# A vision-transformer tower on one core: small products at full size with zero rows, a norm's mean taken out of the weights and its deviation put into the query root

## The chip, the cores and the metric

The kernel runs on one core of one Trainium2 chip. Its time is the device time of one execution of the whole program, in microseconds (us), and the figure for a kernel is the median of its runs. Five engines work beside each other and are named as the profile names them: PE (TensorE, matrix products; PEld is its weight load), DVE (VectorE), ACT (ScalarE), POOL (GpSimd) and SP, which issues transfers.

## The reference, cut to what matters

Thirty-two images of 256 x 256 become 256 tokens of 256 numbers each by a three-level Haar transform and back; a class token is put in front, so T = 257. Then

```python
h = h + _L0_attn_ref(_layernorm(h, axis=-1), L0_attn_wq, L0_attn_wk, L0_attn_wv, L0_attn_wo, ...)
h = h + _L0_ffn_ref(_layernorm(h, axis=-1), L0_ffn_weight, L0_ffn_weight_scale, L0_ffn_bias)
h = h + _L1_attn_ref(_layernorm(h, axis=-1), L1_attn_w_qkv, L1_attn_w_proj, L1_attn_b_proj, ...)
h = h + _L1_ffn_ref(_layernorm(h, axis=-1), L1_ffn_w_gate, L1_ffn_w1, ..., L1_ffn_expert_bias)
```

The parts that the change touches read as follows.

```python
def _layernorm(x, axis=-1, eps=1e-05):
    m = jnp.mean(x, axis=axis, keepdims=True)
    v = jnp.var(x, axis=axis, keepdims=True)
    return (x - m) / jnp.sqrt(v + eps)
...
def _rmsnorm(x, w, eps=EPS):                      # _L0_attn_ref
    var = jnp.mean(x * x, axis=-1, keepdims=True)
    return x * jax.lax.rsqrt(var + eps) * w
xq = _rmsnorm(x @ wq.T, q_norm_w)                 # 1024 wide, 16 heads of 64
xk = _rmsnorm(x @ wk.T, k_norm_w)                 # 256 wide, 4 heads
xv = x @ wv.T
...
amax = jnp.max(jnp.abs(x), axis=-1, keepdims=True)   # _L0_ffn_ref
x_scale = jnp.maximum(amax, 1e-12) / FP8_MAX
qinput = (x / x_scale).astype(FP8)
```

The first attention has a causal window of 128 with a linear bias. The second has 16 heads of 16 numbers, each query and key with a layernorm of its own, then rotary positions and an unmasked softmax over 257 keys. The last block is a shared feed-forward network plus two routed experts of eight.

## The kernel before, in words

Everything lies with the 256 features on the partitions in two halves (C = 2) and the 257 tokens along the free axis. Where tokens must be on the partitions they come in three tiles of 86, 86 and 85.

Each image passes six stages. **token** makes the Haar coefficients. **first** turns them round (`rec` transposed into `h0`, L728), makes the layernorm `n0` (mean product, `cena`, squares, variance product, a Newton root on DVE, the root spread over all rows by a product with the identity, L1447 for `xna`), the projections for q, k and v, the root of the RMS norm (`qks`), and a rough score product in bf16 whose row maxima (`mtok`, "rough0") become the softmax's shift. **att0** is the 16-head attention. **middle** holds norm `n1`, the fp8 product, norm `n2`, the second attention's projections and its per-head norm (`root`, `expand`), rotary positions (`rotate`), products for the last token (`qlast`, `klast`) and a second set of rough maxima ("rough1", L1609). **att1** is the 257 x 257 attention and its projection. **last** holds norm `n3`, the gate and the shared network. After all images a tail does the routing.

The stages of several images run at the same time. Each engine's program is a weave written by hand: a stage is cut into stretches, and the strings `ORDER_0` (att0 of image i, middle of i-1, last of i-2, token of i+1) and `ORDER_1` (att1 of i-1, first of i+1) say letter by letter whose stretch comes next on every engine. One pass through both is a round; 29 rounds have all the stages. Engines wait for each other by counted semaphores, and an engine runs its queue strictly in order, so a wait on PE stops all that is behind it.

All products go through one helper (L681; in the changed kernel L687), so the rows tell them apart by their tiles. Of a product with a contraction of 64, only half of the array's rows are in use. rough0 issues its products in pairs, rows 0 to 63 and rows 64 to 127, into two banks; rough1 takes one head at a time on 64 rows, with `t_qkb` as both operands. Products onto 16 rows (`mtok`, `collect`, the last token) give only 16 columns of weights, and `spread`, `expand` and `vlast` contract over 16 or 32 rows.

## Time and profile before

| | |
|---|---|
| runs, us | 5163.71, 5167.16, 5164.55; median 5164.55 |
| the profiled execution, us | 5130.8 |
| its span, us | 5129.0 |
| granted clock of PE, mean over the span | 0.917 |
| busy, share of the span | PE 88%, PEld 59%, DVE 50%, ACT 31%, POOL 15% |
| moved by DMA | 33.04 MB |

The span is the time from the first to the last recorded instruction. A busy share is a sum over the whole span; it doesn't say which engine is waited for at a given place. The granted clock is a share of full speed: 1.00 is 2.4 GHz and 0.50 is 1.2 GHz, and short stretches show either the one or the other.

### The profile page before, as it was taken

What the parts mean: (1) busy time and instruction counts of PE and PEld (TensorE: products, weight loads), DVE (VectorE), ACT (ScalarE), POOL (GpSimd) and SP (SyncE); (2) the same over time, 40 slices, a digit from 0 to 9 for tenths busy, and PEclk for the clock granted to TensorE, in tenths of its full rate; (3) what the DMA queues carried; (4) which work ended last, traced back from release to release, by engine and by line L of the source; (5) the groups of instructions that cost most, each with busy time, mean ns of one, the idle gap of its engine ahead of it and who ended that gap; (6) DMA issues with size and microseconds to landing.
All of it is one profiled execution on the core that took longest, in us unless ns stands there. A gap on an engine that the chain in (4) does not pass through costs nothing.

```text
span 5129.0 us, 94519 instructions
## 1 busy us (share of the span) xinstructions
PE 4511.7 (88%) x34597; PEld 3038.4 (59%) x34597; DVE 2565.6 (50%) x7614; ACT 1589.8 (31%) x3425; POOL 756.4 (15%) x1764
## 2 busy tenths in 40 slices
PE   4799999999999999999999999999999999999737
PEld 2556666666556666666666666566666656665425
DVE  3355545545554554455545545555554455555342
ACT  1233332333333223333332333333223333332101
POOL 2111111101111111111111101111111111110000
PEclk8799999999999999999999999999999999999766
DMA  1000000000000000000000000000000000000000
GB/s 65 3 3 5 5 5 5 5 3 5 3 5 5 5 5 3 5 3 5 5 5 5 5 3 5 3 5 5 5 5 3 5 3 5 3 3 3 3 29 1
DMA packets 19319, 33.04 MB, mean 6 GB/s; under 512 B 3306, under 2 KB 12912, under 8 KB 18336
## 3 DMA queue, kind: packets, MB, share of 16 engines
q1 hardware_dynamic: 10528, 19.19, 1.2%
q10 hardware_dynamic: 8448, 8.42, 0.6%
q8 instruction: 320, 5.24, 0.4%
q14 instruction: 23, 0.19, 0.0%
HBM read 19.11 MB, written 8.50 MB: 5 GB/s over the span
## 4 chain that ended last, share of the span: by engine, by line
PE 70%; DVE 17%; issue 6%; ACT 6%; ACTq 1%; DMA 0%; SPq 0%; DVEq 0%; POOL 0%; POOLq 0%
PE PS L681 69%; DVE t_mtok L1504 3%; DVE t_mtok L1609 3%; ACT t_h L1187 1%; ACT t_att L1228 1%; DVE t_cena L1439 1%; ACT t_qk L1198 1%; DVE t_u L1575 1%; PE PS L728 1%; ACT t_qk L1199 1%; DVE t_qk L1496 1%; DVE t_smalla L1427 1%; ACT t_att L1294 1%; DVE t_y L1514 1%; DVE t_rsum L1520 1%
## 5 line engine op out<-in xcount | busy, mean ns | idle before, releaser
L1228 ACT ACTIVATE t_att<-PS 86x470 f32<-86x470 f32 x512 | 280.4, 554 | 441.0 <-PE PS L681 440.3
L681 PE MATMUL PS<-t_qr,t_km 64*128 64x256 f32 x2048 | 333.3, 417 | 24.0 <-ACT t_att L1294 22.3
L1504 DVE TENSOR_REDUCE t_mtok<-PS 86x2 f32<-86x172 f32 (+2 forms) x768 | 309.3, 465 | 80.8 <-PE PS L681 80.8
L1609 DVE TENSOR_REDUCE t_mtok<-PS 128x2 f32<-128x512 f32 x512 | 327.6, 684 | 25.9 <-PE PS L681 23.9
L613 POOL TENSOR_TENSOR t_sq<-t_sq 128x258 f32<-128x258 f32 x256 | 173.2, 677 | 1087.5 <-ACT t_sq L1200 1080.2
L1294 ACT ACTIVATE t_att<-PS 128x1024 f32<-128x1024 f32 x256 | 261.6, 1022 | 200.4 <-PE PS L681 199.7
L681 PE MATMUL PS<-t_att,t_vx 86*64 86x214 f32 (+2 forms) x3072 | 304.8, 340 | 1.9 <-ACT t_att L1228 1.9
L681 PEld LDWEIGHTS PS<-t_qk 64*86 64x86 f32 x3072 | 236.3, 165 | 114.0 <-issue 93.4
L681 PE MATMUL PS<-t_qkb 64*128 64x256 bf16 (+3 forms) x2560 | 243.0, 261 | 66.5 <-DVE t_mtok L1609 58.7
L681 PE MATMUL PS<-t_y,t_wo 128*128 128x257 f32 x1024 | 295.8, 412 | 0.0
L681 PE MATMUL PS<-t_qk 64*86 64x214 f32 (+2 forms) x3072 | 295.0, 329 | 0.0
L681 PEld LDWEIGHTS PS<-t_att,t_vx 86*64 86x64 f32 x3072 | 222.1, 154 | 99.7 <-issue 54.3
L1426 DVE TENSOR_SCALAR t_qks<-PS 86x6 f32<-86x6 f32 x32 | 5.1, 160 | 548.9 <-PE PS L681 548.9
L671 POOL PARTITION_ALL_REDUCE t_u<-t_xnb x32 | 63.3, 1979 | 1330.8 <-DVE t_xnb L1447 1330.8
L681 PEld LDWEIGHTS PS<-t_qkb 64*86 64x86 bf16 (+2 forms) x2560 | 92.7, 108 | 271.4 <-issue 190.5
L681 PE MATMUL PS<-t_xna,t_wq 128*128 128x257 f32 x1024 | 243.8, 392 | 1.6 <-DVE t_xna L1447 1.6
L627 POOL TENSOR_SCALAR t_rec<-t_avg,t_w 128x8 f32<-128x8 f32 x32 | 10.3, 321 | 1522.4 <-DVE t_w L1481 1522.4
L681 PEld LDWEIGHTS PS<-t_qr,t_km 64*128 64x128 f32 x2048 | 160.8, 192 | 105.9 <-ACT t_att L1294 43.3
L681 PEld LDWEIGHTS PS<-t_xna,t_wq 128*128 128x128 f32 x1024 | 192.6, 193 | 47.8 <-issue 19.5
L681 PE MATMUL PS<-t_h,t_ones 128*128 128x257 f32 x512 | 139.6, 405 | 91.3 <-DVE t_h L1654 44.8
L681 PEld LDWEIGHTS PS<-t_y,t_wo 128*128 128x128 f32 x1024 | 178.0, 193 | 62.6 <-issue 27.7
L1273 ACT ACTIVATE t_shift<-PS 16x256 bf16<-16x256 f32 x64 | 23.9, 373 | 609.4 <-PE PS L681 608.6
(305 smaller groups left out, 8939.2 us busy)
## 6 DMA issues: line engine op xcount, KB each, us to landing
t_img<-in_x SPq DMA_DIRECT2D x32, 256.0 KB, 2.6
out_tokens<-t_osb ACTq DMA_DIRECT2D x32, 172.0 KB
out_tokens<-t_osb ACTq DMA_DIRECT2D x32, 85.0 KB
t_wq<-in_wq SPq DMA_DIRECT2D x1, 1024.0 KB
t_wo<-in_wo SPq DMA_DIRECT2D x1, 1024.0 KB
t_wq<-in_ew SPq DMA_DIRECT2D x1, 1024.0 KB, 6.9
t_wo<-in_ew SPq DMA_DIRECT2D x1, 1024.0 KB, 9.0
t_ew<-in_ew SPq DMA_DIRECT2D x1, 1024.0 KB, 12.1
```

The lines of the kernel that those rows point to most:

```text
L613: add = G.tensor_tensor(into, into, sq[:, n, :], op=ALU.add)
L671: pool.partition_all_reduce(amax, n1.xn[:, :, :], P, ABSMAX).then_inc(absmax_done.sem, 1)
L681: return pe.matmul(o, l, r, start=start, stop=stop, skip_group_check=loose)
L728: m = pe.transpose(PS[0:64, 5 + r // 4, (r % 4) * P:(r % 4 + 1) * P], rec[:, 168 + 64 * r:168 + 64 * (r + 1)], ident[:, :])
L1187: cp = A(dst, src, ACT.Copy)
L1198: A(qk[0:64, 8 + g, 0:T], src, ACT.Copy)
L1199: A(qk[64:P, 8 + g, 0:T], src, ACT.Copy)
L1228: A(pr0[:, h % 6, :], PS[0:TT, h % 2, 0:W0], ACT.Exp).then_inc(probs0.sem, 1)
L1294: A(pr1[:, 2 * n % 8:2 * n % 8 + 2, :, :], PS[:, 0:2, :].rearrange("p b (t n) -> p b t n", t=2), ACT.Exp).then_inc(probs1.sem, 1)
L1427: ch.step(V.tensor_scalar(y.bitcast(I32), v.bitcast(I32), -0.5, 1597463007.0, ALU.mult, ALU.add))
L1504: m = V.tensor_reduce(mtok[0:TT, t, 2 * j:2 * j + 2], PS[0:TT, b:b + 2, kc:kc + kn], axis=AX_X, op=ALU.max)
L1609: V.tensor_reduce(mtok1[:, :, h:h + 1], PS[:, 4 + h % 2, :].rearrange("p (t n) -> p t n", t=2), axis=AX_X, op=ALU.max).then_inc(rowmax1.se ...
```

## The change

- **The weave.** Both strings are new, and `first` has 30 stretches in place of 34.
- **n0.** Once, ahead of the loop, each column mean over the 256 input features is taken off `wq0`, `wk0` and `wv0` (8 products, 4 DVE subtractions). The projections then read `h0` itself. Mean, centred values and squares are still made, for the variance alone. Variance plus 1e-5 goes into the root on `qks`, which has 9 columns in place of 6; v is scaled when ACT copies it out. The product that spread n0's root and the multiply for `xna` are gone.
- **n1.** The maximum over the features (POOL) is taken of the centred values while DVE makes the root; the maximum and its reciprocal are then each multiplied by the root.
- **Full size.** `rec` is turned by 4 transposes of 128 columns in place of 8 of 64, and ACT copies it out in 8 pieces in place of 4. rough0 and rough1 contract over 128 rows, with zeros in the rows of the other heads. rough1's keys are made per head by ACT, 16 of them; they were 8 DVE instructions (L1594). `mtok`, `mtok1`, `qlast`, `klast`, `identb` (now `identw`), `collect` and `spread` are filled with zeros up to 128 columns or rows, and `expand` contracts over 96 rows. `vlast` goes from one product over 16 rows to four over 128.
- **Waits.** The counted register `roots_due` is replaced by a semaphore for each root.

```diff
-STRETCHES = {"token": 20, "first": 34, "att0": 44, "middle": 45, "att1": 40, "last": 14}
+STRETCHES = {"token": 20, "first": 30, "att0": 44, "middle": 45, "att1": 40, "last": 14}
...
-                wait_next(pool, n_ln, n1.done)
-                pool.partition_all_reduce(amax, n1.xn[:, :, :], P, ABSMAX).then_inc(absmax_done.sem, 1)
+                wait_next(pool, n_ln, n1.centred)
+                pool.partition_all_reduce(amax, n1.cen[:, :, :], P, ABSMAX).then_inc(absmax_done.sem, 1)
...
+            for b, w in enumerate(centred):
+                for c in range(C):
+                    m = mm(PS[:, b, 0:w.shape[2]], ones256[:, :], w[:, c, :], c == 0, c == C - 1)
+                m.then_inc(weight_means, 1)
+            pe.wait_ge(weights_centred, len(centred))
...
-                for r in range(8):
-                    m = pe.transpose(PS[0:64, 5 + r // 4, (r % 4) * P:(r % 4 + 1) * P],
-                                     rec[:, 168 + 64 * r:168 + 64 * (r + 1)], ident[:, :])
+                for r in range(4):
+                    m = pe.transpose(PS[:, 5, r * P:(r + 1) * P], rec[:, 168 + P * r:168 + P * (r + 1)], ident[:, :])
...
-                        m = mm(PS[:, 4 + n % 3, 0:T], w[:, c, j * P:(j + 1) * P], n0.xn[:, c, :],
+                        m = mm(PS[:, 4 + n % 3, 0:T], w[:, c, j * P:(j + 1) * P], h0[:, c, :],
                                c == 0, c == C - 1)
...
-                            m = mm(PS[0:tn, ROUGH[j % 2] + r, kc:kc + kn], qkb[64 * r:64 * r + 64, j, t0:t0 + tn],
-                                   qkb[64 * r:64 * r + 64, 8 + j // 2, k0:k0 + kn], False, t == 2)
+                            m = mm(PS[0:tn, ROUGH[j % 2] + r, kc:kc + kn], qkb[:, j, t0:t0 + tn],
+                                   qkb[:, 8 + 4 * r + j // 2, k0:k0 + kn], False, t == 2)
...
-                    rows = slice(64 * (h % 2), 64 * (h % 2) + 64)
                     for t in range(2):
-                        m = mm(PS[:, 4 + h % 2, 256 * t:256 * t + 256], q1b[rows, h // 8, t * P:(t + 1) * P],
-                               kmb[rows, h // 2 % 4, :])
+                        m = mm(PS[:, 4 + h % 2, 256 * t:256 * t + 256], q1b[:, h // 8, t * P:(t + 1) * P],
+                               kmb[:, h % 4, :])
...
-                A(qkb[:, 8:12, :], qk[:, 8:12, 0:T], ACT.Copy).then_inc(qk0_bf16.sem, 1)
+                for r0, n in ((0, 8), (64, 12)):
+                    A(qkb[r0:r0 + 64, n:n + 4, :], qk[r0:r0 + 64, 8:12, 0:T], ACT.Copy).then_inc(qk0_bf16.sem, 1)
...
+                    A(kmb[:, h % 4, :], qr[:, 2 + h // 8, 0:256], ACT.Copy, scale=headmask[:, h // 8, h:h + 1])\
+                        .then_inc(kmb_ready.sem, 1)
...
+                ch.step(V.tensor_scalar(var, PS[0:TT, 7, 6:9], 1e-5, None, ALU.add))
+                ch.step(V.scalar_tensor_tensor(qks[:, 1, 0:6].rearrange(pairs, b=2),
+                                               var.unsqueeze(2).broadcast_to([TT, 3, 2]), 1e-6,
+                                               PS[0:TT, 7, 0:6].rearrange(pairs, b=2), ALU.mult, ALU.add))
+                newton(ch, *[qks[:, k, :] for k in range(4)], qk0_root)
```

What the new weave does is best seen in the order of an engine's rows. A row is a line of the code, the operation, the tile written and those read, the output's shape, and how many such follow each other; `ISA` and `REGISTER_ALU` are waits and counting. Three places follow.

PE in the loop, where `first` gets its projections under way (`t_smalla` is n0's root, `t_xna` its normalised values, `t_h` the tokens, `t_km` and `t_att` att1's). Before:

```order
L681 MATMUL PS<-t_ones,t_csqa 86x1 x6
L681 MATMUL PS<-t_qr,t_km 128x256 x2
L681 MATMUL PS<-t_shift,t_identh 128x256 x2
L681 MATMUL PS<-t_qr,t_km 128x256 x2
L681 MATMUL PS<-t_shift,t_identh 128x256 x2
L681 MATMUL PS<-t_att,t_v1x 32x256 x4
L681 MATMUL PS<-t_pqlast,t_v1x 32x1 x4
L681 MATMUL PS<-t_att,t_v1x 32x256 x4
L681 MATMUL PS<-t_pqlast,t_v1x 32x1 x4
L681 MATMUL PS<-t_pklast,t_vlast 128x257
L681 MATMUL PS<-t_ident,t_smalla 128x86 x2
L681 MATMUL PS<-t_ident,t_smalla 128x85
```

The same place after the change:

```order
L687 MATMUL PS<-t_shift,t_identh 128x256 x2
L687 MATMUL PS<-t_h,t_ones 128x257 x2
L687 MATMUL PS<-t_h,t_wq 128x257 x2
L1024 REGISTER_ALU
L687 MATMUL PS<-t_qr,t_km 128x256 x2
L687 MATMUL PS<-t_shift,t_identh 128x256 x2
L687 MATMUL PS<-t_qr,t_km 128x256 x2
L687 MATMUL PS<-t_shift,t_identh 128x256 x2
L687 MATMUL PS<-t_h,t_wq 128x257 x4
```

The first projection now stands right behind the mean product; the variance product comes behind the sixth, and no root is spread.

PE from the spreading of the RMS root (`t_qks`) to the first rough product (`t_posq`, `t_qkb`). Before:

```order
L681 MATMUL PS<-t_ident,t_qks 128x86 x2
L681 MATMUL PS<-t_ident,t_qks 128x85
L681 MATMUL PS<-t_qr,t_km 128x256 x2
L681 MATMUL PS<-t_shift,t_identh 128x256 x2
L681 MATMUL PS<-t_qr,t_km 128x256 x2
L681 MATMUL PS<-t_shift,t_identh 128x256 x2
L681 MATMUL PS<-t_att,t_v1x 32x256 x4
L681 MATMUL PS<-t_pqlast,t_v1x 32x1 x4
L681 MATMUL PS<-t_att,t_v1x 32x256 x4
L681 MATMUL PS<-t_pqlast,t_v1x 32x1 x4
L681 MATMUL PS<-t_pklast,t_vlast 128x257
L681 MATMUL PS<-t_qr,t_km 128x256 x2
```

After the change, the end of the same place:

```order
L687 MATMUL PS<-t_shift,t_identh 128x256 x2
L687 MATMUL PS<-t_att,t_v1x 32x256 x4
L687 MATMUL PS<-t_pqlast,t_v1x 32x1 x4
L687 MATMUL PS<-t_att,t_v1x 32x256 x4
L687 MATMUL PS<-t_pqlast,t_v1x 32x1 x4
L687 MATMUL PS<-t_pklast,t_vlast 32x257 x4
L792 ISA
L795 ISA
L687 MATMUL PS<-t_posq,t_pick 86x471 x2
L687 MATMUL PS<-t_qkb 86x86 x2
L687 MATMUL PS<-t_qkb 86x172 x2
L687 MATMUL PS<-t_qkb 85x213 x2
```

Before, a block of scores, one of contexts and another of scores lay between the root and rough0; now a block of scores and one of contexts do, and the waits for v and for the bf16 keys (L792, L795) follow.

DVE in the loop, where rough1 is reduced (`t_mtok` here is `mtok1`; `t_y` is att0's output). Before:

```order
L1609 TENSOR_REDUCE t_mtok<-PS 128x2
L1608 REGISTER_ALU
L1609 TENSOR_REDUCE t_mtok<-PS 128x2
L1513 REGISTER_ALU
L1514 TENSOR_TENSOR t_y<-t_y,PS 128x257
L1594 TENSOR_SCALAR t_qkb<-t_qr,t_pairmask 128x256
L1608 REGISTER_ALU
L1609 TENSOR_REDUCE t_mtok<-PS 128x2
```

After:

```order
L1675 TENSOR_REDUCE t_mtok<-PS 128x2
L1674 REGISTER_ALU
L1675 TENSOR_REDUCE t_mtok<-PS 128x2
L1584 REGISTER_ALU
L1585 TENSOR_TENSOR t_y<-t_y,PS 128x257
L1674 REGISTER_ALU
L1675 TENSOR_REDUCE t_mtok<-PS 128x2
```

The key instruction between the reductions is gone from DVE.

## Rows read from the trace of the kernel before

**Rows 1.** The page, part 4: the chain that ended last, by engine.

```profile
PE 70%; DVE 17%; issue 6%; ACT 6%; ACTq 1%; DMA 0%; SPq 0%; DVEq 0%; POOL 0%; POOLq 0%
```

**Rows 2.** Windows: length, busy us (x) of PE PEld DVE ACT POOL, clock, DMA, GB/s.

```profile
358.00:4660.00 4302.00, 3950.40 (x30629) 2657.34 (x30627) 2235.87 (x6753) 1417.00 (x3082) 682.19 (x1578) 0.94 0.02 5
```

**Rows 3.** The chain in order of time: start, us, what.

```profile
516.26 18.89 PE PS L681 x120
...
4659.57 18.92 PE PS L681 x120
```

**Rows 4.** Windows of the studied round at half clock.

```profile
1103.90:1114.10 10.20, 10.20 (x70) 7.42 (x69) 5.13 (x10) 1.49 (x4) 0.00 (x0) 0.50 0.01 2
1151.70:1155.10 3.40, 3.40 (x12) 1.88 (x13) 3.25 (x9) 0.61 (x2) 2.98 (x9) 0.50 0.00 0
```

**Rows 5.** Timeline of PE there: start, us, instruction, count, [idle before, releaser].

```profile
1103.42 1.17 PE L681 MATMUL PS<-t_ident,t_smalla 86*128 86x86 f32 x6 [1.52 <-DVE t_smalla L1431]
1104.53 1.83 PE L681 MATMUL PS<-t_att,t_vx 86*64 86x214 f32 x12
...
1115.31 1.02 PE L681 MATMUL PS<-t_att,t_vx 86*64 86x214 f32 x12
```

**Rows 6.** Timeline of PE in the same round: other idle times, and two products.

```profile
1129.48 0.59 PE L681 MATMUL PS<-t_posk,t_pick 128*86 128x470 bf16 x2 [0.51 <-ACT t_att L1228]
...
1166.46 0.91 PE L681 MATMUL PS<-t_qkb 64*128 64x256 bf16 x4 [0.85 <-DVE t_mtok L1609]
...
1180.06 1.03 PE L728 MATMUL PS<-t_ident,t_rec 128*64 128x128 f32 x8 [1.08 <-DVE t_h L1526]
...
1183.71 1.14 PE L681 MATMUL PS<-t_h,t_ones 128*128 128x257 f32 x4 [1.33 <-ACT t_h L1187]
...
1190.32 0.90 PE L681 MATMUL PS<-t_ident,t_smalla 86*128 86x86 f32 x6
...
1205.77 1.09 PE L681 MATMUL PS<-t_wv,t_xna 128*86 128x256 f32 x4 [0.31 <-ACT t_sq L1200]
1207.60 1.09 PE L681 MATMUL PS<-t_wv,t_xna 128*85 128x256 f32 x4 [0.74 <-ACT t_sq L1200]
...
1211.92 1.54 PE L681 MATMUL PS<-t_ident,t_qks 86*128 86x86 f32 x12 [1.10 <-DVE t_qks L1431]
...
1217.22 0.70 PE L681 MATMUL PS<-t_qr,t_km 64*128 64x256 f32 x4 [0.74 <-ACT t_att L1294]
```

**Rows 7.** Timeline of PE: 64-row bf16 products, each with the row behind it.

```profile
1163.38 0.40 PE L681 MATMUL PS<-t_qkb 64*128 64x256 bf16 x4
1163.71 1.13 PE L681 MATMUL PS<-t_y,t_wo 128*128 128x257 f32 x4
...
1219.03 0.40 PE L681 MATMUL PS<-t_qkb 64*86 64x86 bf16 x6
1219.36 0.59 PE L681 MATMUL PS<-t_posq,t_pick 128*86 128x471 bf16 x2
```

**Rows 8.** Timeline of DVE: the twelve scalings of q and k.

```profile
1213.50 4.79 DVE L1496 SCALAR_TENSOR_TENSOR t_qk<-t_qk,t_qkw,PS 128x257 f32<-128x257 f32 x12 [1.43 <-PE PS L681]
```

**Rows 9.** Groups by form, whole span: count, busy us, mean ns, idle before, releaser.

```profile
L1609 DVE TENSOR_REDUCE t_mtok<-PS 128x2 f32<-128x512 f32 x512 | 327.6, 684 | 25.9 <-PE PS L681 23.9
...
L1594 DVE TENSOR_SCALAR t_qkb<-t_qr,t_pairmask 128x256 bf16<-128x256 f32 x256 | 94.1, 378 | 0.0
...
L1187 ACT ACTIVATE t_h<-PS 64x256 f32<-64x256 f32 x128 | 79.5, 621 | 114.0 <-PE PS L728 112.9
...
L671 POOL PARTITION_ALL_REDUCE t_u<-t_xnb x32 | 63.3, 1979 | 1330.8 <-DVE t_xnb L1447 1330.8
...
L681 PEld LDWEIGHTS PS<-t_qkb 64*128 64x128 bf16 x1024 | 41.3, 95 | 173.8 <-issue 93.0 <-DVE t_mtok L1609 44.7 <-DVE t_qkb L1594 34.5
L681 PEld LDWEIGHTS PS<-t_qkb 64*86 64x86 bf16 x1024 | 40.6, 115 | 97.5 <-issue 97.5
...
L1209 ACT ACTIVATE t_qkb<-t_qk 128x1028 bf16<-128x1028 f32 x32 | 34.0, 1061 | 118.5 <-DVE t_qk L1496 118.5
```

More of the change, by code:

```diff
@@ L603, in first @@
             def first(i):
-                yield from nothing("", 2)(i)
-                yield from nothing("", 5)(i)
+                yield from nothing("", 3)(i)
                 if isinstance(i, int) and i < 2:
@@ L710, in layernorm @@
                 yield
-                pe.wait_ge(nm.done.sem, nm.done.at(i, 1))
+                if nm is not n1:
+                    pe.wait_ge(nm.done.sem, nm.done.at(i, 1))
             def token(i):
@@ L732, in first @@
                 yield
-                yield from layernorm(n0, i)
+                pe.wait_ge(n0.src_ready.sem, n0.src_ready.at(i, 1))
+                for c in range(C):
+                    m = mm(PS[:, 7, 0:T], ones256[:, :], h0[:, c, :], c == 0, c == C - 1)
+                m.then_inc(n0.mean_done.sem, 1)
+                yield
                 for n in range(10):
                     w, j = (wq0, n) if n < 8 else (wk0, n - 8)
+                    if n == 6:
+                        pe.wait_ge(n0.squared.sem, n0.squared.at(i, 1))
+                        for t in range(3):
+                            for c in range(C):
+                                mm(PS[0:TT, 7, 6 + t:7 + t], n0.csq[:, c, t * TT:(t + 1) * TT], ones256[:, 0:1],
+                                   c == 0, c == C - 1)
                     if n >= 3:
@@ L989, in context @@
                                False, loose=True)
-                    mm(PS[:, 2 + g % 2, 0:T], vlast[:, 4 * g:4 * g + 4, :], pklast[:, :], False, True,
-                       loose=True).then_inc(pv1.sem, 1)
+                    for h in heads:
+                        k = 32 * (h % 4)
+                        m = mm(PS[k:k + 32, 2 + g % 2, 0:T], vlast[:, h, :], pklast[:, :], False, True, loose=True)
+                    m.then_inc(pv1.sem, 1)
                 halves = (slice(0, 64), slice(64, P))
@@ L1267, in middle, with rough_keys @@
                 A(q1b[:, :, :], qr[:, 0:2, :], ACT.Copy).then_inc(q1b_ready.sem, 1)
+                def rough_keys(h):
+                    if h >= 4:
+                        act.wait_ge(rowmax1.sem, rowmax1.at(i, h - 3))
+                    A(kmb[:, h % 4, :], qr[:, 2 + h // 8, 0:256], ACT.Copy, scale=headmask[:, h // 8, h:h + 1])\
+                        .then_inc(kmb_ready.sem, 1)
                 yield
+                for h in range(4):
+                    rough_keys(h)
                 yield
-                yield from idle(8)
+                for h in range(4, H + 4):
+                    if h < H:
+                        rough_keys(h)
+                    if h % 2:
+                        yield
                 act.wait_ge(max1_turned.sem, max1_turned.at(i, 1))
@@ L1443, in layernorm @@
                 yield
-                root(ch, *[nm.small[:, k, :] for k in range(4)], PS[0:TT, nm.var_bank, 0:3], 1e-5, nm.root_done)
+                root(ch, i, *[nm.small[:, k, :] for k in range(4)], PS[0:TT, nm.var_bank, 0:3], 1e-5, nm.var_done,
+                     nm.root_done)
                 yield
+                if nm is n1:
+                    yield
+                    return
                 dve.wait_ge(nm.root_wide.sem, nm.root_wide.at(i, 1))
@@ L1488, in first @@
                 yield from idle(2)
-                yield from layernorm(n0, i, ch)
-                yield from idle(13)
-                root(ch, *[qks[:, k, :] for k in range(4)], PS[0:TT, 7, 0:6], 1e-6, qk0_root)
+                dve.wait_ge(n0.mean_done.sem, n0.mean_done.at(i, 1))
+                V.tensor_tensor(n0.cen[:, :, :], h0[:, :, :], over(PS[:, 7, 0:T], C), op=ALU.subtract)\
+                    .then_inc(n0.centred.sem, 1)
+                yield from idle(14)
+                dve.wait_ge(qk0_sums.sem, qk0_sums.at(i, 1))
+                var, pairs = qks[:, 1, 6:9], "p (t b) -> p t b"
+                ch.step(V.tensor_scalar(var, PS[0:TT, 7, 6:9], 1e-5, None, ALU.add))
[3 more added lines that the diff above has]
+                newton(ch, *[qks[:, k, :] for k in range(4)], qk0_root)
                 ch.end()
@@ L1818, in tables @@
     own = hd[None, None, :] == 4 * np.arange(4)[None, :, None] + k[:, None, None] // 32
-    t["collect"] = (own & (k[:, None, None] % 32 == 16)).astype(np.float32)
+    t["collect"] = np.zeros((P, 4, P), np.float32)
+    t["collect"][:, :, 0:H] = own & (k[:, None, None] % 32 == 16)
     tile_head = 8 * np.arange(4)[None, :, None] + k[None, None, :] // 16
-    t["expand"] = (np.arange(32)[:, None, None] == tile_head).astype(np.float32)
-    t["spread"] = own.transpose(2, 1, 0).astype(np.float32)
+    t["expand"] = (np.arange(96)[:, None, None] % 32 == tile_head).astype(np.float32)
+    t["tilemask"] = (np.arange(96)[:, None] // 32 == np.arange(T)[None, :] // TT).astype(np.float32)
+    t["spread"] = np.zeros((P, 4, P), np.float32)
+    t["spread"][0:H] = own.transpose(2, 1, 0)
     rot = np.zeros((P, P), np.float32)
```

178 lines of the change are left out of this document (101 added, 77 removed).

## The prediction

> **What bounds the kernel now.** I read the chain first: of what ended last, 70% is PE, 17% DVE and 6% ACT [rows 1]. PE is the bound, and the rest is PE waiting for a short step elsewhere. The windows say where: between 358 and 4660 us PE is busy for 3950 of 4302 us, 92%, so only 8% is left to win from waits; but its clock there is 0.94 and not 1.00 [rows 2]. The chain has the same long piece once a round; its first and last full appearances, 516.26 and 4659.57, are 28 rounds apart [rows 3], so a round is 147.98 us and 29 rounds are 4291 us of the span of 5129. What a round gains counts 29 times; the rest hardly matters.
>
> A clock of 0.94 out of two levels, 0.50 and 1.00, is half speed for 12% of the time: 17.8 us a round. The windows of one round find two such stretches: 10.20 us from 1103.9 in which PE is busy without a break, and 3.40 us from 1151.7 [rows 4]. What half speed costs is read from one product group at either level: the twelve `vx` products take 1.83 us at 1104.53 and 1.02 at 1115.31 [rows 5], 1.79 times as long. So 17.8 us at half clock hold what takes 9.9 at full clock, and the clock costs 7.9 us a round on average, twice what any one wait costs.
>
> What was PE doing before it fell? At 1103.42 it had been idle for 1.52 us, waiting for DVE's root of a norm [rows 5], and before that it ran one-column products (the variances) and score products on 64 rows. The second fall comes while `expand` products on 32 rows of weights alternate with waits. What it does when the clock returns is 128-row work. That is the pattern I go by: idle time together with products that leave rows of the array empty. This change removes both: rough0, rough1, `spread`, `expand`, `vlast` and the last token's products fill the rows or columns with zeros, and several waits go.
>
> By the Trainium skill ("TensorE: Matmul & The Clock Gate", Part 1) the gate follows how busy PE has been recently. The 10.20 us at half clock, busy without a break [rows 4], do not agree with busy time alone; if the rule held alone, zero rows would give nothing back (rival A).
>
> **The change part by part, at full clock, per round.**
>
> The half of the round with `first` (ORDER_1):
> - `rec`: the eight transposes take 1.03 us [rows 6]; four that move as many columns each take half. -0.5.
> - n0's root is no longer spread: the product at 1190.32 takes 0.90 [rows 6], of which some 0.1 overlaps its neighbours. -0.8.
> - Waits before the v products, 0.31 and 0.74 [rows 6]: v now has banks of its own and att1 blocks between. -1.05.
> - The wait for the RMS root, 1.10 [rows 6]: the Newton root has two more steps, some 0.4 us, but the order puts two blocks of scores and one of contexts between it and its use, about 4 us. -1.1. If that cover were gone it would be +0.4.
> - The wait of 0.74 for ACT's exponentials [rows 6]: more lies between. -0.7.
> - The mean product waits 1.33 for ACT's four copies, 0.62 each [rows 6, 9]. Eight half-sized copies: between 2.5 us (time goes by size) and 5.0 (time goes by count); a copy's fixed share suggests some 3.0. +0.4, bounds 0 to +2.5.
> - Before rough0: DVE's first four scalings must be done, at 4.79 us for twelve [rows 8] 1.6 us, then ACT copies the keys in two pieces on 64 partitions where it was one of 1.06 us on 128 [rows 9]. A copy's time goes with the columns, which are the same, so 2.1 us, and another 1.05 for the queries. That is 1.6 + 2.1 + 1.05, 4.8 us, behind the spread root; PE has a block of scores and one of contexts to cover it, which before lay between the spread root's end at 1213.46 and the idle time ahead of 1217.22 [rows 6], 3.0 us. The third block that stood there has moved to the far side. +1.9, bounds 0 to +3.
> - rough0 on full rows: its six 64-row products take 0.33 us, from 1219.03 to the next row's start [rows 7]. Whether the two 64-row halves run at the same time decides the price: from nothing, if they ran one after the other anyway, to 0.33 more for each of 8 pairs of heads, if they overlapped fully. 0.33 us for six products of 86 to 213 columns is more than one such stream and less than two, so I take 0.14: +1.1, bounds 0 to +2.6.
> - `mtok` turned onto 128 columns: +0.3, for weights that load longer.
>
> Sum: -4.2 + 3.7 = -0.5. The waits that go are nearly paid back by the wait before rough0 and by fuller products.
>
> The half with att0 and middle (ORDER_0):
> - The start: the wait of 1.52 [rows 5] is for n1's root. The new order puts the root's product ahead of the last score group. Against it the squares and sums come earlier by one group. I take half of it gone, -0.7, bounds -1.5 to 0.
> - The wait of 0.51 for ACT [rows 6] has another group ahead: -0.5.
> - rough1 is paced by DVE: two reductions of 0.68 for each product pair, and a key instruction of 0.38 between [rows 9]; PE waits 0.85 there [rows 6], and a second time in the round by as much. Six of the eight key instructions stood between reductions, 2.2 us of DVE's time. With them gone the two waits of 1.7 shrink to about 0.8: -0.9. The keys go to ACT, 16 of some 0.4 us; in that stretch ACT is idle, which covers them.
> - rough1 on full rows: 0.33 to the next start for two heads [rows 7]; +0.1 each, +0.8, bounds 0 to +2.6.
> - `rec` waits 1.08 for DVE's sum [rows 6]. The last `wo` product now lies ahead of the last-token scores: -0.3.
> - n1: POOL's maximum, 1.98 us [rows 9], no longer stands behind the root but beside it; DVE gives up one multiply and takes two smaller ones. att0's products cover this chain before and after. 0; without that cover it would be -2.
> - Last-token products wait for DVE or for a copy in a new place: from -0.7 to +0.7, one reduction either way. Taken: 0.
>
> Sum: -1.6. Together **-2.1 us a round at full clock**.
>
> The clock: between nothing (A) and all of the 7.9 us (B), I expect two thirds back, 5.3. What stays is a stretch after the two norms' variance products, which the new order puts directly behind each other at the start of the round, and one around the new idle before rough0. **Sum: -7.4 us a round**, 29 rounds: -215.
>
> Once: centring the weights costs 4 pieces of 2 products and a DVE subtraction on up to 1024 numbers a row, some 9 us; 0.7 MB more tables, 2 us; two lone `first` stages are shorter by some 3 us each; the last image gains a few us. Together 0, bounds -15 to +15.
>
> The profiled execution, span 5129.0 and time 5130.8, would become 4916; the median of the runs lies 33.7 us above it, so against 5164.55 I say 4950.
>
> By the Trainium skill ("TensorE: Matmul & The Clock Gate", Part 3, packing small matmuls) products in different row groups run at the same time, so zero rows throw a speed-up away. The trace agrees in part: 0.33 us for a row of six rough0 products [rows 7]. By the rule at its full size the sum would be that of rival D.
>
> **The rivals.**
>
> A: the clock stays. If what pulls it down is idle time alone, and the idle time only moves (the new wait of 1.9 before rough0 for the old ones), only the 2.1 us remain: -61, 5104. For it: idle time does stand before the fall [rows 5]. Against: PE is busy without a break in the 10.20 us, and the clock stays down. 0.13.
>
> B: the half clock goes wholly: -2.1 - 7.9 = -10.0, 4875. For it: nearly all empty-row products are filled. 0.14.
>
> C, on the other side: full-row products show their weight loads. A load is 115 ns for rough0's and 95 for rough1's [rows 9], and as long as two halves of the array are used in turn one can load while the other computes. On full rows, 48 x 0.115 + 32 x 0.095 = 8.6 us a round of loads come bare, 6.7 more than the 1.9 I have. With the clock not back either: -2.1 + 6.7 = +4.6 a round, 5298. It turns slower where added PE work exceeds the 6 us or so of waits and products saved. Against it: the load engine's idle time ahead of these loads is mostly its own issue (93.0 and 97.5 us), so there is room to load early. 0.07. With the clock back by two thirds the same mechanism ends at 5145, 0.04.
>
> D: the two 64-row halves did run side by side, in full. rough0 and rough1 then stand at their upper bounds, 16 x 0.33 = 5.3 us a round in place of 1.9, with the clock back as forecast: -4.0 a round, 5048. For it: the short 0.33 [rows 7]. Against: rough1 runs one head at a time, with nothing beside it. 0.06.
>
> That the change doesn't do what it says: the zero rows might not count as work at all. Its time is that of A.
>
> **How the numbers follow.** The forecast of 4950, with its bounds from 4900 to 5020, has 0.56; A 0.13, B 0.14, C 0.07 and 0.04, D 0.06. The range from 4850 to 5105 takes in B, D, the forecast and most of A. What a measurement of this kernel can tell from no change is about 0.2%, 10 us. Faster 0.88 (all but C and a part of A's upper bound), the same 0.04, slower 0.08.
>
> **What would show it.** In the profile after: a round in the chain of waits of 140 to 141 us; a clock above 0.97 in the middle window; the twelve `vx` products near 1.02 us and not 1.83 at the start of the round; an idle time of about 1.9 us on PE before the first `t_posq,t_pick`, released by ACT; no wait on `t_qks`; rough1's waits for `t_mtok` under 0.5; the six products on full rows at 0.45 us and not 0.66. It is wrong if half clock stays at 12% with fuller rows (A), or if the groups of rough0 and rough1 take twice their time (C, D).

## The result, and the profile after

The changed kernel takes 4752.51 us (four runs, 4738.65 to 4758.95) against 5164.13: a ratio of 0.920, 95% interval 0.918 to 0.922, 8.0% faster. The forecast was 4950 with a range from 4850 to 5105. The direction was right, the gain was nearly twice as large, and the time lies below the range. The profiled execution took 4758.95 us, its span 4757.1. Executions over 1.5% above the fastest of their kernel are left out of all figures; that concerns e3 alone, which keeps one of four (5004.9 us; the others took 5096 to 5105).

The page's busy times and chain, after:

```profile
PE 4203.1 (88%) x35061; PEld 3164.4 (67%) x35061; DVE 2428.9 (51%) x7052; ACT 1891.5 (40%) x4097; POOL 753.0 (16%) x1764
...
PE 74%; DVE 11%; ACT 7%; issue 7%; DMA 0%; SPq 0%; POOL 0%; ACTq 0%; DVEq 0%; POOLq 0%
```

PE has more instructions than before and is busy 309 us less (it was 4511.7). DVE's share of the chain fell from 17% to 11% [rows 1]. To compare stages I cut both traces at the mean product of norm 3 (`t_h,t_ones`, eight records behind the projection of att1), which stands once at the start of each round: the first, and the 30th, which is 29 rounds on. Windows of the kernel before, in the columns of [rows 2]:

```profile
0.00:356.82 356.82, 240.69 (x1688) 162.02 (x1688) 138.59 (x437) 92.82 (x210) 72.28 (x185) 0.88 0.08 25
356.82:4647.81 4290.99, 3941.09 (x30537) 2650.03 (x30538) 2229.49 (x6728) 1412.78 (x3074) 680.21 (x1577) 0.94 0.02 5
4647.81:5129.00 481.19, 329.88 (x2373) 226.34 (x2373) 197.50 (x449) 84.17 (x141) 3.94 (x2) 0.73 0.03 9
```

And after:

```profile
0.00:334.09 334.09, 225.99 (x1697) 166.32 (x1698) 137.70 (x411) 105.58 (x241) 72.44 (x185) 0.89 0.09 29
334.09:4292.05 3957.96, 3656.53 (x30943) 2767.44 (x30944) 2097.85 (x6206) 1686.11 (x3683) 676.59 (x1577) 0.96 0.02 5
4292.05:4757.10 465.05, 320.55 (x2421) 230.60 (x2421) 193.33 (x435) 99.84 (x173) 3.94 (x2) 0.73 0.03 10
```

The span fell by 371.9 us: 333.0 in the 29 rounds (147.97 to 136.48 us each), 22.7 ahead of them and 16.1 behind. The middle window splits a round further. Its clock, read from the trace to four digits where the window prints two, is 0.9415 before and 0.9621 after, which is 17.3 and 10.4 us of a round at half speed; with the 1.79 of [rows 5] each of them costs 0.44. That gives:

| per round, us | before | after | change | forecast |
|---|---|---|---|---|
| length | 147.97 | 136.48 | -11.5 | -7.4 |
| at half clock | 17.3 | 10.4 | -6.9 | |
| cost of it | 7.6 | 4.6 | -3.1 | -5.3 |
| the rest, at full clock | 140.3 | 131.9 | -8.4 | -2.1 |

The same windows tell idle time from products. PE is idle for 12.1 us of a round before (4290.99 less 3941.09, over 29) and 10.4 after: -1.7, where the wait terms of the forecast add up to -3.0. So at full clock the products got about 6.7 us shorter, where their terms add up to +0.9. The miss lies in the products, and the waits gave less than forecast.

PE's timeline in one round after the change, the places of [rows 6] and [rows 7]:

```profile
1024.46 0.80 PE L687 MATMUL PS<-t_ident,t_smalla 86*128 86x86 f32 x6
...
1046.27 0.59 PE L687 MATMUL PS<-t_posk,t_pick 128*86 128x470 bf16 x2 [0.68 <-ACT t_att L1259]
...
1070.85 1.11 PE L687 MATMUL PS<-t_qr,t_qlast 128*128 128x257 f32 x4 [0.96 <-DVE t_klast L1664]
...
1075.96 0.60 PE L687 MATMUL PS<-t_rsum,t_sumback 128*128 128x257 f32 x2
1076.40 0.60 PE L687 MATMUL PS<-t_qkb 128*128 128x256 bf16 x4
1076.84 1.03 PE L687 MATMUL PS<-t_y,t_wo 128*128 128x257 f32 x4
...
1091.87 0.63 PE L741 MATMUL PS<-t_ident,t_rec 128*128 128x128 f32 x4 [0.88 <-ACT t_pqlast L1321]
...
1095.82 1.14 PE L687 MATMUL PS<-t_h,t_ones 128*128 128x257 f32 x4 [2.04 <-ACT t_h L1213]
...
1120.23 1.57 PE L687 MATMUL PS<-t_ident,t_qks 86*128 86x86 f32 x12
...
1126.81 0.59 PE L687 MATMUL PS<-t_posq,t_pick 128*86 128x471 bf16 x2 [2.16 <-ACT t_qkb L1244]
...
1134.44 0.58 PE L687 MATMUL PS<-t_qkb 128*86 128x86 bf16 x6
1134.86 0.56 PE L687 MATMUL PS<-t_posq,t_pick 128*86 128x471 bf16 x2
```

Most of the waits that were forecast came so. The product of n1's root (`t_smalla`) no longer waits (it was 1.52, half was expected to stay), `t_qks` doesn't either, rough1 waits for nothing, and the two waits for ACT that were forecast at 1.75 and 1.9 are 2.04 and 2.16. Against them stand waits that were taken at nothing: 0.96 us for `t_klast` ahead of the last token's products, and 0.68 for ACT ahead of `t_posk`, where 0.51 was expected to go. The products grew as forecast too: six rough0 products take 0.42 us to the next start (0.33 before, 0.47 forecast), four rough1 products 0.44 (0.33 and 0.43). What was not forecast is beside them. The `wo` and `sumback` products next to rough1 have become shorter: before, `t_y,t_wo` took 1.13 us in [rows 7], here 1.03, and a pair of `t_rsum,t_sumback` takes 0.44 to the next start, 1075.96 to 1076.40, where it took 0.53.

### The profile page after: what moved, and what is told of

It reads as the page before. It is cut to its first block, busy times and chain, and to the rows that moved or that the text cites. A ratio compares the mean times of both kernels' runs of the same rounds, so it can differ in the third digit from the quotient of the medians.

```text
span 4757.1 us, 94785 instructions
## 1 busy us (share of the span) xinstructions
PE 4203.1 (88%) x35061; PEld 3164.4 (67%) x35061; DVE 2428.9 (51%) x7052; ACT 1891.5 (40%) x4097; POOL 753.0 (16%) x1764
## 4 chain that ended last, share of the span: by engine, by line
PE 74%; DVE 11%; ACT 7%; issue 7%; DMA 0%; SPq 0%; POOL 0%; ACTq 0%; DVEq 0%; POOLq 0%
PE PS L687 73%; ACT t_h L1213 2%; DVE t_mtok L1575 2%; DVE t_mtok L1675 1%; ACT t_qk L1228 1%; DVE t_qr L1656 1%; DVE t_qk L1567 1%; DVE t_sq L1654 1%; ACT t_qk L1227 1%; ACT t_att L1338 1%; ACT t_qkb L1244 1%; ACT t_att L1259 1%; DVE t_qr L1658 1%; ACT t_qkb L1240 0%; DVE t_h L1720 0%
## 5 line engine op out<-in xcount | busy, mean ns | idle before, releaser
L687 PE MATMUL PS<-t_qkb 128*128 128x256 bf16 (+3 forms) x2560 | 322.3, 255 | 9.0 <-DVE t_mtok L1675 1.4
L1303 ACT ACTIVATE t_qkb<-t_qr,t_headmask 128x256 bf16<-128x256 f32 x512 | 249.9, 506 | 170.6 <-DVE t_mtok L1675 153.3
L687 PEld LDWEIGHTS PS<-t_qkb 128*86 128x86 bf16 (+2 forms) x2560 | 219.5, 115 | 113.5 <-issue 17.4
L687 PE MATMUL PS<-t_att,t_vx 86*64 86x214 f32 (+2 forms) x3072 | 288.0, 326 | 0.9 <-ACT t_att L1259 0.9
L687 PE MATMUL PS<-t_y,t_wo 128*128 128x257 f32 x1024 | 268.9, 385 | 0.0
L687 PE MATMUL PS<-t_h,t_wq 128*128 128x257 f32 x1024 | 257.1, 401 | 0.0
L677 POOL PARTITION_ALL_REDUCE t_u<-t_cenb x32 | 63.4, 1981 | 1139.3 <-DVE t_cenb L1498 1139.3
L687 PEld LDWEIGHTS PS<-t_h,t_wq 128*128 128x128 f32 x1024 | 199.3, 199 | 38.9 <-issue 9.5
L687 PE MATMUL PS<-t_posq,t_pick 128*86 128x471 bf16 x512 | 156.8, 390 | 77.4 <-ACT t_qkb L1244 75.3
```

The costliest lines, as they stand in the source:

```text
L677: pool.partition_all_reduce(amax, n1.cen[:, :, :], P, ABSMAX).then_inc(absmax_done.sem, 1)
L687: return pe.matmul(o, l, r, start=start, stop=stop, skip_group_check=loose)
L1303: A(kmb[:, h % 4, :], qr[:, 2 + h // 8, 0:256], ACT.Copy, scale=headmask[:, h // 8, h:h + 1])\
```

## The experiments

All but e7, e14 and e15 start from the changed kernel. "Round" is the length between the first and the 30th mark, over 29, of the profiled execution; "full" is that less the cost of half clock, from the granted clock of the same window, read from the trace to more digits than the windows print. Ratios are to the kernel before on the same chip; the times of different chips differ by up to 0.7% for one kernel, so kernels are compared by ratio.

| kernel | us | ratio (95%) | round | clock | full |
|---|---|---|---|---|---|
| before | 5164.1 | 1 | 147.97 | 0.942 | 140.3 |
| after | 4752.5 | 0.920 (0.918 to 0.922) | 136.48 | 0.962 | 131.9 |
| e1 rough1 on 64 rows | 4833.1 | 0.935 (0.931 to 0.939) | 139.70 | 0.942 | 132.6 |
| e2 rough0 on 64 rows | 4784.0 | 0.925 (0.920 to 0.930) | 137.31 | 0.957 | 132.1 |
| e3 16-wide products narrow | 5004.9 (one run) | 0.969 (no interval) | | | |
| e4 all three small | 5072.2 | 0.980 (0.975 to 0.985) | 147.16 | 0.916 | 136.3 |
| e5 as e3, same instruction count | 4781.9 | 0.932 (0.929 to 0.934) | 136.06 | 0.978 | 133.4 |
| e6 as e4, same instruction count | 4862.1 | 0.946 (0.942 to 0.950) | 139.48 | 0.954 | 133.9 |
| e7 sizes on the kernel before | 5136.3 | 1.000 (0.998 to 1.002) | 148.44 | 0.927 | 138.9 |
| e9 wide variance products | 4685.0 | 0.907 (0.902 to 0.911) | 134.15 | 0.986 | 132.4 |
| e10 maximum behind the root | 4771.5 | 0.920 (0.914 to 0.927) | 137.52 | 0.957 | 132.3 |
| e11 split keys | 4741.2 | 0.916 (0.911 to 0.922) | 136.22 | 0.961 | 131.5 |
| e12 split keys and copies | 4637.8 | 0.898 (0.895 to 0.902) | 130.82 | 0.996 | 130.3 |
| e13 e12 and e9 | 4582.8 | 0.888 (0.885 to 0.890) | 130.66 | 0.998 | 130.4 |
| e14 before, wide variance | 5116.3 | 0.992 (0.990 to 0.995) | 147.12 | 0.950 | 140.6 |
| e15 e7, wide variance | 5131.6 | 0.994 (0.992 to 0.996) | 148.63 | 0.927 | 139.0 |

### e1 to e4: one size undone at a time

```diff
-                        m = mm(PS[:, 4 + h % 2, 256 * t:256 * t + 256], q1b[:, h // 8, t * P:(t + 1) * P],
-                               kmb[:, h % 4, :])
+                        m = mm(PS[:, 4 + h % 2, 256 * t:256 * t + 256], q1b[rows, h // 8, t * P:(t + 1) * P],
+                               kmb[rows, h % 4, :])
```

> Base is the changed kernel; rough1's products read only the 64 rows in which the head's keys are not zero, nothing else changes. Theory A (a product on part of the array makes its full-size neighbours dearer, about 0.1 us each time PE goes from one kind to the other): the row of four rough1 products goes from 0.45 us back to 0.33, but the products around it (wo 0.87, sumback 0.44 start to start) go back to 0.97 and 0.53; net +0.07 a pair of heads, +0.6 us a round, about +15 to +25 us in all at the same clock. Theory B (the prediction's term: zero rows cost 0.1 us a pair and the neighbours do not care): -0.8 us a round, -25 us. Theory C (empty rows pull the clock down): on top of either, more of each round at half clock, up to +1.5 us a round, +45 us.

e1 is 1.5% of the time before slower than the changed kernel. Its full-clock round is 0.7 us longer, near theory A's 0.6 and not the -0.8 of the prediction; that alone is some 20 us. The larger part is the clock: 0.942 in place of 0.962, 2.5 us a round.

e2 makes the same edit on `qkb` in rough0:

> Base is the changed kernel; rough0's products go back to pairs of 64 rows. Theory A: six products 0.42 us -> 0.33, the picks before them 0.43 -> 0.53, +0.01 to +0.1 a pair of heads with the next neighbour, +0.3 to +0.8 us a round, +10 to +25 us. Theory B: -1.1 us a round, -32 us. Theory C: more half clock after rough0, which stands at the end of the round just ahead of the stretch in which the clock falls: up to +3 us a round, +90 us.

It lies between 0.920 and 0.930 and just reaches the changed kernel's interval; its full-clock round is 0.2 us longer. The sign of the prediction's term (-32 us) is not borne out, a clear gain of the full rows isn't either.

e3 gives the 16-wide products their narrow shapes again, for one:

```diff
-                    m = mm(PS[:, 0, 0:T], collect[:, g, :], zz[:, g, :], g == 0, g == 3)
+                    m = mm(PS[0:H, 0, 0:T], collect[:, g, 0:H], zz[:, g, :], g == 0, g == 3)
```

> Base is the changed kernel; the outputs of 16 rows and the contractions over 16 rows are narrow again (mtok, mtok1, last-token products, collect, spread, vlast in one product of 16 rows), rough0, rough1 and expand stay full. Theory A: spread 0.44 -> 0.63 and the same again for its neighbours, vlast, mtok: +1.5 to +2.5 us a round, +45 to +75 us. Theory B (the prediction's): -0.3 us a round, -10 us.

> Base is the changed kernel; the three edits before together: every small product but expand and the rec transposes is small again, while the new weave, the centred weights and n1's chain stay. Theory A with C: +3 us a round at full clock and +3 at the clock, +170 us. Theory B: -2.2 us a round, -65 us. Theory D (the gain is the new order and the shorter norms, sizes hardly matter): within 30 us of the changed kernel.

Both came out far slower than the changed kernel, by 4.9% and 6.0% of the time before, some 250 and 310 us, beyond every theory. PE's waits, a stretch of its timeline in e4 and the instruction queue in its idle time show why:

```profile
PE PS L687 <- issue: 126.2, 28, 5.0
...
1071.18 3.47 PE L687 MATMUL PS<-t_y,t_wp 128*128 128x257 f32 x8
1079.23 3.79 PE L687 MATMUL PS<-t_h,t_ones 128*128 128x257 f32 x8 [4.58 <-issue]
...
q8 instruction: 1, 0.02, 1.4%
```

Between the last product of a round and the first of the next, where the loop jumps back, PE stands for 4.4 to 5.0 us with no releaser, where it waits 1.5 us for DVE in the changed kernel. The last row is the instruction queue's from 1074.7 to 1079.2, inside this idle time: it moves one piece of 16 KB there. Such a transfer starts in this idle time at all 27 jumps between full rounds, in e4 and in e3, and at none of them in the changed kernel. Half clock in the first 40 us behind the jump grew from 7.1 us a round in the changed kernel to 19.1 in e4. e3's trace has the same waits (124.3 us in 28 times). My edit had put one `vlast` product in the place of four and so shortened the loop.

### e5 and e6: the same with the loop's instruction count kept

> As e3, but vlast keeps its four products (on 16 rows of weights each), so that the loop of PE has the changed kernel's number of instructions. In e3 PE stood 4.5 us at the loop's back edge with no releaser, in 27 of 29 rounds, where it stands 1.5 us in the changed kernel. Theory E (that wait is the fetch of the loop's first instructions, and depends on where the loop lies in the instruction stream, not on the products' sizes): the wait is back at 1.5 us and the time falls from e3's 5005 to 5097 us to 4790 to 4830 us. If sizes cause the wait, it stays at 4.5 us and the time at 5000 to 5100 us.

> As e4, with vlast in four products of 16 rows. By theory E the 4.6 us at the back edge fall to 1.5 us, and what is left of e4's +320 us over the changed kernel is what sizes are worth: by theory A (cheaper neighbours) with C (the clock) +130 to +200 us, of which +2 to +3 us a round at full clock; by theory B (the prediction's terms) -2 us a round at full clock and up to +5 at the clock, +90 us at most; by theory D (the order is all) within 30 us.

With `vlast` as four products on 16 rows the wait at the back edge was 1.5 us again in every round, no transfer of instructions starts in it, half clock behind it fell from 19.1 us in e4 to 2.9 in e6, and the ratios fell from 0.969 to 0.932 and from 0.980 to 0.946. So some 180 to 190 us of e3 and e4 were where the loop lay in the instruction stream and what the stall did to the clock, not product sizes; theory E holds. By the Trainium skill ("Runtime: NRT & Kernel Launch", Instruction fetch mechanics) a taken branch whose target is not in the fetched window has to fetch it before execution goes on; the 4.58 us with a transfer of instructions inside agree with that. No run here varied the placement alone, so which placement stalls stays open.

e6 is the fair undoing of sizes: 2.6% of the time before slower than the changed kernel, 2.0 us a round at full clock and 1.0 at the clock. It leaves `expand` and the transposes as the change made them. e5's profiled execution was the fastest of its five (4749, the others 4776 to 4789), so its round of 136.06 flatters it; by ratio it costs 1.2%.

### e7: sizes laid on the kernel before

> Base is the kernel before, with its weave, its norms and its waits; rough0 and rough1 on full rows (rough1's keys from ACT, per head), outputs and contractions of 16 filled with zeros, vlast in four products. The rec transposes and expand stay small. If sizes carry the gain whatever the order: 4970 to 5030 us (-130 to -200). If sizes only pay in the new order (prediction's signs of the rough terms): 5100 to 5230 us. DVE loses 6 key instructions of 0.38 us between reductions, which alone gives up to 0.9 us a round.

No gain: 1.000. At full clock the round is 1.4 us shorter, but half clock rose from 17.3 to 21.5 us. Two windows of a round show where, ahead of and in the longest fall:

```profile
1290.00:1296.90 6.90, 6.90 (x76) 4.60 (x72) 3.62 (x17) 2.69 (x6) 0.00 (x0) 1.00 0.00 0
1296.90:1314.00 17.10, 16.79 (x72) 11.30 (x72) 11.18 (x32) 5.61 (x14) 13.77 (x35) 0.50 0.04 12
```

It begins in the stretch of `expand` and `rotate`, where [rows 4] had 3.40 us and this one 17.10. Not every round has the long fall: from 40 to 85 us behind a round's start, half clock rose from 5.1 us before to 9.0 on the mean of the 29. `expand` is the product that e7 left on 32 rows, next to `sumsel` with 32 columns. PE was busy for all of the 6.90 us ahead of the fall.

### e8: the two mechanisms by themselves

Products of a constant by a constant, 128 rows and 128 columns of weights ("full") or less, two and two in turn, then the same sorted, then 250 small ones in a row:

```diff
+                for k in range(50):
+                    probe("full", 2, cols)
+                    probe(kind, 2, cols)
+                probe("full", 100, cols - 1)
+                probe(kind, 100, cols - 1)
```

> The changed kernel with a stretch of extra bf16 products ahead of the loop, none of which the result uses: two full products and two on 64 rows (then on 16 rows, then of 16 columns) in turn, 50 times; the same 200 products sorted, 100 full and 100 small; and 250 small ones in a row behind a stretch of full ones. Theory A: the alternating stretch takes 100 x about 0.1 us longer than the sorted one, some 10 us on 21, for rows; 0 for columns if only rows matter. Theory B: both take the same. Theory C: the long stretches of 16 rows, and perhaps of 64, fall to half clock though PE is busy all the time, and those of full products don't; if only busy time counts, none does.

The windows of this stretch, all of one execution: in turn, sorted full and sorted small for 64 rows; in turn for 16 rows; the three for 16 columns; and the long stretches of 64 rows, 16 rows and 16 columns.

```profile
57.57:89.51 31.94, 31.94 (x203) 11.17 (x200) 0.00 (x0) 0.00 (x0) 0.00 (x0) 1.00 0.00 1
89.51:100.36 10.85, 10.85 (x101) 9.70 (x101) 0.00 (x0) 0.00 (x0) 0.00 (x0) 1.00 0.00 0
100.36:111.22 10.86, 10.86 (x102) 9.33 (x101) 0.00 (x0) 0.00 (x0) 0.00 (x0) 1.00 0.01 2
127.60:174.50 46.90, 46.90 (x202) 12.22 (x200) 0.00 (x0) 0.00 (x0) 0.00 (x0) 0.59 0.00 1
221.64:252.63 30.99, 30.99 (x202) 10.48 (x200) 0.00 (x0) 0.00 (x0) 0.00 (x0) 1.00 0.00 1
252.63:263.15 10.52, 10.52 (x101) 9.70 (x100) 0.00 (x0) 0.00 (x0) 0.00 (x0) 1.00 0.01 2
263.15:273.67 10.52, 10.52 (x101) 8.92 (x101) 0.00 (x0) 0.00 (x0) 0.00 (x0) 1.00 0.01 2
290.15:317.55 27.40, 27.40 (x252) 23.43 (x251) 0.00 (x0) 0.00 (x0) 0.00 (x0) 1.00 0.01 1
333.65:383.73 50.08, 50.08 (x252) 34.84 (x251) 0.00 (x0) 0.00 (x0) 0.00 (x0) 0.54 0.00 1
402.10:429.50 27.40, 27.40 (x252) 22.43 (x251) 0.00 (x0) 0.00 (x0) 0.00 (x0) 1.00 0.00 1
```

**The price of a change of size.** 200 products in turn take 31.94 us, the same 200 sorted 10.85 + 10.86 = 21.71. The difference, 10.23 us over 100 changes, is 0.10 us for each. The lines at 221.64 to 273.67 are the same with products of 16 columns: 30.99 against 21.04, again 0.10 us. The small product itself costs what the full one does, 0.109 us. So rows and columns both count, and it is the going from one size to the other that is paid; what in the engine costs it, the runs don't show. In the rounds I counted how often PE goes from one size to another (32, 64 or 128 rows, 32, 64 or 128 columns): 103 times before and 51 after. 52 changes at 0.10 would be 5.2 us a round, an estimate from e8. e6 has 97 and e7 has 59, so nearly all of them go with the sizes and only 6 with the new order. Against them stands the longer time of the full products themselves, above all of rough0 and rough1: 8 times 0.09 and 8 times 0.11 us, 1.6 in all. e6 has 46 changes more than the changed kernel, 4.6 us at e8's price. Less the 1.6 it should lose 3.0 us a round at full clock, and it loses 2.0, so about a microsecond of this estimate is not accounted for.

**What the clock follows.** 250 products on 64 rows (290.15) or of 16 columns (402.10) keep full clock. 250 on 16 rows (333.65) have a mean clock of 0.54, though PE is busy for 50.08 of 50.08 us; so do full ones in turn with those of 16 rows (127.60), 0.59. By the Trainium skill ("TensorE: Matmul & The Clock Gate", Part 1) the gate follows how busy PE has been. This trace doesn't agree if busy means time: the columns streamed and the busy share are the same in the lines at 290.15 and 333.65, only the rows differ.

### e9, e14, e15: the one-column variance products

```diff
-                        m = mm(PS[0:TT, nm.var_bank, t:t + 1], nm.csq[:, c, t * TT:(t + 1) * TT],
-                               ones256[:, 0:1], c == 0, c == C - 1)
+                        m = mm(PS[0:TT, nm.var_bank, 64 * t:64 * t + 64], nm.csq[:, c, t * TT:(t + 1) * TT],
+                               ones256[:, 0:64], c == 0, c == C - 1)
```

> Base is the changed kernel; the variance products of norms 1, 2 and 3 stream 64 columns in place of one (the extra columns hold the same sum and are not read), at the start of the round among other places. A product there takes 84 ns from start to start whatever it streams, its weight load of 86 columns being the longer part, so the full-clock time hardly moves (+0.3 us a round at most). If the clock falls because the array has little to do in those 2 us between the wait of 1.5 us and the next products (theory C), half clock falls from 10.4 us a round to 3 to 7, -1.5 to -3 us a round, -45 to -90 us. If only waits and busy time count, no change within 15 us.

e9 is 1.3% of the time before faster than the changed kernel with more to compute, and its window of the rounds has this clock:

```profile
334.60:4225.00 3890.40, 3577.95 (x30943) 2706.16 (x30943) 2097.83 (x6206) 1684.96 (x3683) 673.72 (x1577) 0.99 0.02 5
```

```profile
1007.18 1.13 PE L687 MATMUL PS<-t_ones,t_csqa 128*86 128x64 f32 x12
1008.14 1.08 PE L687 MATMUL PS<-t_ones,t_csqb 128*86 128x64 f32 x12
```

The 12 products of a norm take 0.96 us from start to start, and 0.94 with one column in the changed kernel. Theory C is right for the start of the changed kernel's rounds: in the first 40 us of a round half clock fell from 7.1 to 0.1 us, with nothing changed but what these products stream.

> Base is the kernel before, with nothing but the four norms' variance products on 64 columns. By theory C the half clock at the start of its rounds (17.3 us a round) is the price of empty product time there: it falls to 8 to 12 us, -2.5 to -4 us a round, -70 to -120 us, 5020 to 5070. If waits alone pull the clock down, as rival A of the prediction had it, no change within 15 us.

> e7 with the same edit. e7 was no faster than the kernel before although PE went between sizes 44 times less in a round and its full-clock time fell by 1.4 us a round: half clock had grown from 17.3 to 21.5 us. If the clock alone ate the gain, this one falls by more than e14: 4970 to 5040. If fuller rows really cost PE time in the old order, it stays within 15 us of e14 or above it.

In the old order it does not carry as far. e14 gains 0.8%, less than expected, and e15 is not faster than e14 although its full-clock round is 1.6 us shorter: its clock stays at 0.927, as e7's was. So the missing gain of e7 isn't the variance products' doing. That its fall stands behind `expand` on 32 rows is what the windows show; that `expand` causes it was not tried. With the new order and `expand` on 96 rows, e6 has 0.9 us of half clock in that stretch, with all other products small.

### e10: the maximum behind the root again

> Base is the changed kernel; POOL's maximum for the fp8 scale waits for norm 1's root again, so it no longer runs beside it (the third part of the change undone). The prediction gave this part 0, and -2 us a round without cover. If att0's products cover it: within 10 us. If the fp8 product waits: up to 2.0 us a round, +58 us, with an idle time ahead of the product of t_qkb and t_w8b.

The ratio is 0.920 (0.914 to 0.927), the changed kernel's. The prediction's 0 for this part holds within the 0.7% that the run can tell. The maximum is still taken of the centred values there, so only its time beside the root was undone.

### e11 to e13: the two waits for ACT

```diff
+                rough_half(0)
                 yield
                 for n in range(2):
                     act.wait_ge(qk0_ready.sem, qk0_ready.at(i, 4 * n + 8))
+                    if n:
+                        rough_half(2)
```

> Base is the changed kernel; ACT copies only the first two key groups for rough0 before the queries, the other two after them, so that PE's wait of 2.16 us ahead of the first rough product is one copy of 1.05 us shorter: -1 us a round, and some half clock behind the wait goes with it, -30 to -60 us. If DVE's scalings set that wait and not ACT's queue, nothing changes.

> As e11, and the eight copies out of the rec transposes are shared: ACT takes those of the even tokens, DVE those of the odd ones. PE's wait of 2.04 us ahead of the mean product falls by half of the copies, some 1.4 us: another -1.4 us a round, -40 us beside e11. If DVE is late there because of att1's key masks ahead of it in its queue, the gain is smaller, or turns to +.

> e12 and e9 together: both ACT waits shorter, and the variance products 64 columns wide. If the clock's part and the waits' part add: 4638 less some 30 to 60 us, 4575 to 4610 us. If e12 has already brought back the half clock that e9 brings, within 15 us of e12.

e11's gain, if there is one, is within the uncertainty (0.911 to 0.922): the wait fell from 75.3 to 56.2 us in all, 0.6 us a round, not 1.0. e12 gained 2.1% of the time before. PE's longest waits for ACT over the whole span, in the changed kernel and then in e12, in us, times and the longest:

```profile
PE PS L687 <- ACT t_qkb L1244: 75.3, 32, 5.1
PE PS L687 <- ACT t_h L1213: 67.7, 32, 3.3
```

```profile
PE PS L688 <- ACT t_qkb L1253: 56.2, 32, 4.5
```

And the two places in e12's timeline of PE:

```profile
1063.43 1.11 PE L688 MATMUL PS<-t_h,t_ones 128*128 128x257 f32 x4 [0.50 <-ACT t_h L1215]
...
1093.80 0.59 PE L688 MATMUL PS<-t_posq,t_pick 128*86 128x471 bf16 x2 [1.57 <-ACT t_qkb L1253]
```

The wait before the mean product is 0.50 us where it was 2.04, the one before rough0 1.57 where it was 2.16: 2.1 us a round. The profiled round is 5.7 us shorter, since it is at half clock for only 1.2 us in place of 10.4; the half clock at the round's start is gone there too, with the one-column products as they were. But the profiled execution (4585.4) was the fastest of five. By the ratios e12 gained some 3.8 us a round, so the waits were worth nearly twice their length. e13 adds e9 and is the fastest kernel here, 4582.8 us, 11.2% under the kernel before and 3.5% under the change. Its profiled round is as e12's; the ratios differ because e12's other executions (up to 4653) had more half clock than the profiled one (a mean clock of 0.945 to 0.952 over the span, and 0.962).

## Why the prediction was right and wrong, point by point

- **What bounds, and what counts 29 times.** Right: 333 of 372 us came from the rounds. The once-only part was put at 0, with bounds of 15; it was -38.8 us. The stages ahead of the loop have the same products and waits as the loop's, and I had allowed them only some 3 us for each lone `first`; what they gained beyond it was not traced.
- **Full-size products.** The step that failed: "+1.1", "+0.8" and "+0.3" us a round for rough0, rough1 and `mtok`, +2.2 in all. The products' own prices were right (0.42 and 0.44 us for the groups). Missing was the price at their borders. A trace of it stands in [rows 7]: `t_y,t_wo` behind a 64-row product has 1.13 us, and 1.03 behind a full one after the change. Together the sizes gave -1.4 us (e7) to -2.0 us (e6) a round at full clock, 3.6 to 4.2 us away from the +2.2. Rivals C and D are out by the groups' own times: on full rows they took 0.42 and 0.44 us, not the 0.66 of twice their time.
- **Waits, weave and centred weights.** This failed in size too. I had -4.3 us at full clock; what is left beside e6's sizes is 140.3 - 133.9 = 6.4. It was not the waits. Most of those I named went as said, and the 1.52 at the start went wholly, but PE's idle time fell by 1.7 us and not 3.0, since waits came in that I had taken at nothing or not named: 0.9 us a round for `t_klast` (my bound was 0.7), 0.7 ahead of the turning of `mtok1` and 0.5 for `t_y`. The rest is in products. Read start to start in both traces, at full clock and over 29 rounds, e6 spends 0.9 us less on spreading roots, 0.4 less on the `rec` transposes, 0.4 less on `expand`, and 0.8 less on rough0 and rough1, where the group behind each of the two vanished waits took 0.91 us [rows 6] and the others 0.40. Some 2 us lie scattered over the norms' and projections' products. They are not fewer changes of size, as e6 has 97 and the kernel before 103; how much is the weave and how much the centring was not separated.
- **The clock.** The place and the kind of work were right: half clock at the start and in the `expand` stretch, after waits and products that fill little of the array. Its return was mis-sized: 3.1 us a round where 5.3 were forecast. The `expand` stretch came back (5.1 to 0.9 us of half clock), the start of the round did only in part (10.2 to 7.1), and there I had named the variance products as what stays. I took their share too low: they were left at one column, and e9 shows that they hold the clock down. Rival A (nothing comes back) and rival B (all does) are both out for the change itself; e12 shows that B's end can be reached.
- **n1's maximum.** Right: 0 (e10).

## What to carry to other kernels

Count how often PE goes from one product size to another, not only how many products there are: here a change from 128 to 64 rows or to 16 columns, or back, costs 0.10 us, as much as a product of 256 columns, and padding a small product with zeros to its neighbours' size can take two changes away for less than their price. It isn't a gain by itself: laid on the kernel before, the same padding left the time where it was, since half clock grew (e7). Where PE falls to half clock, look at what filled the array ahead of it, not at PE's busy share, and price a wait there at more than its length. When an experiment shortens a loop, keep its instruction count, or read the wait at the back edge first.

## What was not expected of the hardware

- A change of product size costs 0.10 us on rows (128 and 64) and on columns (128 and 16) alike (e8).
- 250 back-to-back products on 16 rows ran at a mean clock of 0.54, the same on 64 rows at 1.00 (e8, one execution).
- Twelve variance products that stream 64 columns take 0.96 us where those with one column take 0.94, and raise the mean clock of the rounds from 0.96 to 0.99 (e9).
- The jump at the end of the loop cost 4.5 us in one placement of PE's program, with a transfer of instructions inside, and nothing beyond a wait of 1.5 us for DVE in another that differs by a few instructions (e4, e6).
